# The products of a factorisation layer in a ring of batch tiles, in bunches that share a bank, with own banks for the key scores, and with three of four batch tiles split

## The chip, the cores and the metric

The kernel runs on one core of a Trainium2 chip. Engines are TensorE (PE, and PEld for its weight loads), VectorE (DVE), ScalarE (ACT), GpSimd (POOL) and the DMA queue of SyncE (SP). The metric is the device time in microseconds; every time below is of one execution or the median of three.

## The reference

A recommendation tower over a batch of 1024. For each sample, 50 rows of 300 numbers are gathered from embedding tables. Two attention heads (scores by a small layer, exp, softmax over the 50 rows) pool them, and a linear layer makes a vector h of 300 features. The costly part is the factorised cross layer: for all 44,850 pairs i<j of features, `h[i] * h[j] * (v[i]·v[j])` times a weight row `w7[pair]` of 300 numbers, summed over the pairs. Its sum and h go through a linear layer w8 to `out8` (300 numbers). Then 200 key scores `sum(label_embedding[b, k, :] * out8[b, :])` are taken for each sample, and a small perceptron (216, 512, 256, 1) gives one number for each sample. All data is float32.

## The kernel before

**Tiles and steps.** The batch is 8 tiles of 128 samples. The pairs are cut into 355 steps (KT) of 128 pairs: 60 "window" steps and 11 "left" steps in each of 5 groups. A step p belongs to every batch tile t that is active, `JOIN[t] <= p < JOIN[t] + 355`; up to four (NS) are active, each in a slot with its own accumulating PSUM bank. So one load of weights serves up to four batch tiles. A tile joins as soon as its attention is done, and the whole run is 1024 steps (NSTEP) and some 80 loops of key scores behind them.

**One step.** `features(p)` on PE spreads one feature over 128 partitions, one matmul of 128 columns for each active tile, into one of two PSUM banks (`ABANK + p % 2`); at left steps a second one goes into the bank MISC, and ACT copies it out (`left_rows`). `products(p)` on DVE multiplies it with the other features and the gate into `full` (L706, at left steps L700). `add(s)` on PE multiplies `full` with w7 into the accumulators.

**Whole and split.** In a whole step `add` takes `full` and w7 as float32 (L1167). From step FROM on, and with three or four tiles active, a step is split: ACT rounds the product to `crossH` (`high_part`, L910), POOL makes the rest `crossL` (`low_part`, L567), w7 is rounded and split in the same way (`high_weights` L919 on ACT; `low_weights` L573 on POOL, of every fourth pair L715 on DVE), and PE makes three float32r matmuls for each batch tile: H·wH and H·wL (L1156) and L·wH (L1160).

**Order.** Everything is in one order by a loop over s, written out for each engine. At s, PE issues features(s+6), then add(s), then units (transposes and small products of attention, joins, heads), then pooled rows of attention (L996, L999). DVE issues products(s+6), then a share of attention: 50 score instructions for each half tile (`scores`, L596), spread over BESIDE[n] steps, and in one of the last steps `maxima`, a chain of small instructions, with ScalarE's exponentials (L795, L803) before and behind it. When out8 of a tile is there, DVE has key scores instead (`key_scores`, L727), Z_RATE of them per step. `plan()` places the units and key scores.

**Who waits for whom.** features(p) waits for products(p-2), whose bank it takes. products(p) waits for features(p) and for its place in `full` (NF = 6 places of four tiles each): for add(p-6) where that step is whole, for low_part(p-6) where it is split. SP loads w7 a pair of steps at a time into a ring of 4 (WS), six steps ahead at most, and chunks of five keys into a ring of 5, in one queue. All key scores read out8 from one bank (OUT8), so out8 of tile t is computed (L1073, L1075) only behind the last key score of tile t-1. POOL also issues the gathers (L557).

Of the kernel before, what the change touches and what calls it, by code (L numbers as in the profile page):

```python
# [14 lines left out]
P = 128  # L15
# [28 lines left out]
for n_ in range(WIN):  # L44
    ORDER.append(("window", n_))
    if n_ % 5 == 4 and n_ // 5 < LEFT:
# [16 lines left out]
ZR = 5  # L63
Z_RATE = {4: 2.4, 3: 2.3, 2: 2.1, 1: 0.9, 0: 5.0}
# [87 lines left out]

def runs(s):
# [31 lines left out]

PAIR_BEGIN = [s for s in range(NSTEP) if s % KT % 2 == 0]
# [13 lines left out]

def split_steps(s):

    return SPLIT_SUM[s]
# [7 lines left out]
def on_pool(r):  # L211

    return r % (4 if len(active(PAIR_BEGIN[SPLIT_PAIRS[r]])) == NS else 4) != 0
# [8 lines left out]
def plan():  # L222


    taken, at = set(), {}

    def place(key, s):
        while s in taken or tile_of(s + 1 + LA)[1] == "left":
            s += 1
        taken.add(s)  # L230
        at[key] = s
        return s
# [10 lines left out]
    for t in range(1, BT):  # L243
        prev = BEFORE[t]
        s = max(split_at[t], END[prev] - LA if prev is not None else JOIN[t] - LA - 16)
# [3 lines left out]
        assert s < JOIN[t] - LA, (t, s, JOIN[t])  # L249
# [5 lines left out]
    while t < BT:  # L255
        if t not in fin and s >= END[t] + 1 and (t == 0 or s > zend[t - 1]):
            a = place(("fin", t, 0), s)
            fin[t] = a + 2
        if t in fin and s > fin[t]:
            credit = min(credit + Z_RATE[len(active(s + LA))], 8.0)  # L260
# [21 lines left out]

UNIT = {}
for key_ in [("tail", 0, u_) for u_ in range(H_UNITS)] + [("join", 0, u_) for u_ in range(JOINS)]:
    UNIT[key_] = len(UNIT)
for s_ in range(-LA, LOOPS):
    if s_ + LA < NSTEP and tile_of(s_ + LA)[1] == "left":
        UNIT["left", s_ + LA, 0] = len(UNIT)
    for key_ in UNITS_OF.get(s_, ()):
        UNIT[key_] = len(UNIT)  # L290
# [25 lines left out]
def build(nc, t_table, t_ids, t_offs, t_le, t_w7, t_vi, t_vj, t_att, t_w5, t_w6, t_w8, t_bias,  # L316
# [6 lines left out]
    with ctx:  # L323
# [36 lines left out]
        full = sb("full", [P, NF, NS * P])  # L360
# [106 lines left out]

        block = ctx.enter_context(nc.Block())

        @block.sync  # L470
        def _(sp):
# [65 lines left out]
        def _(pool):  # L537
# [24 lines left out]
            def low_part(p):  # L562
                n = len(active(p)) * P
# [3 lines left out]
                nc.gpsimd.tensor_tensor(crossL[:, p % NH, 0:n], full[:, p % NF, 0:n],  # L567
# [8 lines left out]
            for s in range(-LA, NSTEP):  # L576
# [3 lines left out]
                if s + LA < NSTEP and is_split(s + LA):  # L580
                    low_part(s + LA)

        @block.vector
        def _(dve):
# [101 lines left out]
            def products(p):  # L686
                c, kind, m = tile_of(p)
                dve.wait_ge(spread_i, p + 1)
                if p >= NF:
                    if is_split(p - NF):  # L690
                        dve.wait_ge(low, split_steps(p - NF))
                    else:
                        dve.wait_ge(summed, p - NF + 1)
# [3 lines left out]
                if kind == "left":  # L697
# [3 lines left out]
                        full[:, p % NF, cols(0, n)], ps[:, ABANK + p % 2, cols(0, n)],  # L701
                        gate[:, p % KT:p % KT + 1], bsel[:, left_count(p) % 2, cols(0, n)], ALU.mult, ALU.mult)
                else:
                    g = c + GROUPS * split_index(m)[0]
                    for n, at, w in runs(p):
                        last = nc.vector.scalar_tensor_tensor(  # L706
                            full[:, p % NF, cols(n, w)].rearrange("p (t b) -> p t b", b=P),
                            ps[:, ABANK + p % 2, cols(n, w)].rearrange("p (t b) -> p t b", b=P),
# [9 lines left out]
            def key_scores(t, a, b):  # L718
                for k in range(a, b):
# [5 lines left out]
                    if k % ZK == 0:  # L725
                        dve.wait_ge(le_in[c % ZR], (c // ZR + 1) * 16)
                    last = nc.vector.scalar_tensor_tensor(  # L727
                        le[:, c % ZR, k % ZK, :], le[:, c % ZR, k % ZK, :], 1.0, ps[:, OUT8, 0:EMB],
# [23 lines left out]
            for s in range(-LA, LOOPS):  # L752
                if s + LA < NSTEP:
                    products(s + LA)
# [3 lines left out]
                if beside(s):  # L758
                    n, i, size = beside(s)
                    if n < 2 * BT:  # L760
                        if i < size - 2:
                            scores(n, share(XT, size - 2, i))
                        if i == size - 3:
# [512 lines left out]
```

## Time and profile before

| | |
|---|---|
| time, three runs | 2114.89, 2123.12, 2123.4 us, median 2123.12 |
| profiled execution: time, span | 2125.27 us, 2123.5 us |
| PE busy | 1776.2 us (84%) |
| DVE busy | 1674.7 us (79%) |
| POOL busy | 1334.9 us (63%) |
| ACT busy | 848.0 us (40%) |
| mean granted TensorE clock | 0.936 |
| DMA | 473.24 MB, mean 223 GB/s |

The chain of waits gives PE 49%, DVE 25%, issue 14% and DMA 6% of the span, so neither engine alone sets the time, and the stages have to be read one by one. The steps of the schedule stand in the trace at these times, by counting the instructions of `add`: steps 0 to 126 (one active tile) at 110.4 to 260.1 us, 127 to 217 (two) to 444.8, 218 to 304 (three) to 696.1, 306 to 354 (four, split) to 799.4, 355 to 845 (three and four, split but for four single steps) to 1745.0, 846 to 953 (two) to 1886.5, 954 to 1023 (one) to 1959.2, and key scores and the last perceptron to 2123.5 us.

### The profile page before, as it was taken

What the parts mean: (1) busy time and instruction counts of PE and PEld (TensorE: products, weight loads), DVE (VectorE), ACT (ScalarE), POOL (GpSimd) and SP (SyncE); (2) the same over time, 40 slices, a digit from 0 to 9 for tenths busy, and PEclk for the clock granted to TensorE, in tenths of its full rate; (3) what the DMA queues carried; (4) which work ended last, traced back from release to release, by engine and by line L of the source; (5) the groups of instructions that cost most, each with busy time, mean ns of one, the idle gap of its engine ahead of it and who ended that gap; (6) DMA issues with size and microseconds to landing.
All of it is one profiled execution on the core that took longest, in us unless ns stands there. A gap on an engine that the chain in (4) does not pass through costs nothing.

```text
span 2123.5 us, 34710 instructions
## 1 busy us (share of the span) xinstructions
PE 1776.2 (84%) x10436; PEld 1467.2 (69%) x10436; DVE 1674.7 (79%) x6380; ACT 848.0 (40%) x2025; POOL 1334.9 (63%) x1163
## 2 busy tenths in 40 slices
PE   0488888889798999999999999999999999987021
PEld 0254555555565999889999999989999887664011
DVE  5588788788885447995499869969996997977977
ACT  3343434435442555545555555455455540000000
POOL 7746555656650898988799989869998970000000
PEclk9789999999999999999999999999999999999555
DMA  6567765655551346874278758758886897988976
GB/s 186 154 190 239 208 177 160 172 159 157 154 152 47 104 147 227 283 253 146 76 256 284 259 193 285 245 176 265 271 266 208 296 322 293 373 316 280 399 274 262
DMA packets 142630, 473.24 MB, mean 223 GB/s; under 512 B 21798, under 2 KB 22095, under 8 KB 142314
## 3 DMA queue, kind: packets, MB, share of 16 engines
q1 hardware_dynamic: 123242, 409.55, 57.4%
q0 software_dynamic: 19200, 61.47, 10.4%
q8 instruction: 84, 1.38, 0.3%
q14 instruction: 104, 0.85, 0.1%
HBM read 470.93 MB, written 0.00 MB: 222 GB/s over the span
## 4 chain that ended last, share of the span: by engine, by line
PE 49%; DVE 25%; issue 14%; DMA 6%; POOL 4%; ACT 3%; SPq 0%; DVEq 0%; POOLq 0%; ACTq 0%
PE ps L1167 15%; PE ps L1156 13%; DVE le L727 8%; PE ps L1160 6%; DVE full L706 6%; PE ps L1130 6%; DVE junkv L596 5%; DMA w<-in_w 5%; PE ps L999 2%; PE ps L1027 2%; PE ps L1095 2%; POOL crossL L567 2%; DVE w7L L715 2%; POOL x L557 1%; DVE full L700 1%
## 5 line engine op out<-in xcount | busy, mean ns | idle before, releaser
L567 POOL TENSOR_TENSOR crossL<-full,crossH 128x512 fp32r<-128x512 f32 (+1 forms) x536 | 654.4, 1240 | 171.2 <-ACT crossH L910 164.9
L706 DVE SCALAR_TENSOR_TENSOR full<-ps,gate,wins 128x512 f32<-128x512 f32 (+3 forms) x894 | 505.4, 569 | 253.1 <-PE ps L1130 150.0
L727 DVE SCALAR_TENSOR_TENSOR le<-le,ps 128x300 f32<-128x300 f32 x1600 | 656.7, 456 | 16.4 <-PE ps L1075 16.4
L1156 PE MATMUL ps<-w7H,crossH 128*128 128x300 f32 x1966 | 561.7, 304 | 18.3 <-DVE w7L L715 16.6
L1167 PE MATMUL ps<-w,full 128*128 128x300 f32 x1748 | 548.6, 439 | 16.5 <-DMA w<-in_w 16.2
L1156 PE MATMUL ps<-w7L,crossH 128*128 128x300 f32 x1966 | 555.8, 300 | 0.0
L910 ACT ACTIVATE crossH<-full 128x512 fp32r<-128x512 f32 (+1 forms) x536 | 319.7, 597 | 454.3 <-DVE full L706 366.9
L1130 PE MATMUL ps<-hT,pick 128*128 128x512 f32 (+3 forms) x1059 | 411.4, 394 | 81.0 <-DVE full L706 66.3
L557 POOL DMA_INDIRECT x<-in_table,idx x400 | 392.3, 981 | 125.9 <-issue 114.6
L1156 PEld LDWEIGHTS ps<-w7H,crossH 128*128 128x128 f32 x1966 | 369.7, 188 | 32.8 <-DVE w7L L715 23.5
L1156 PEld LDWEIGHTS ps<-w7L,crossH 128*128 128x128 f32 x1966 | 370.8, 189 | 14.7
L1167 PEld LDWEIGHTS ps<-w,full 128*128 128x128 f32 x1748 | 315.1, 198 | 85.1 <-DMA w<-in_w 20.1
L1160 PE MATMUL ps<-w7H,crossL 128*128 128x300 f32 x1966 | 358.1, 301 | 0.0
L596 DVE SCALAR_TENSOR_TENSOR junkv<-x,wv 128x300 f32<-128x300 f32 x800 | 333.9, 467 | 24.7 <-DMA x<-in_table,idx 21.7
L1130 PEld LDWEIGHTS ps<-hT,pick 128*128 128x128 f32 x1059 | 202.2, 193 | 200.0 <-DVE full L706 127.0
L573 POOL TENSOR_TENSOR w7L<-w,w7H 128x600 fp32r<-128x600 f32 x201 | 299.8, 1492 | 4.3 <-ACT w7H L919 3.7
L1160 PEld LDWEIGHTS ps<-w7H,crossL 128*128 128x128 f32 x1966 | 298.4, 188 | 0.0
L919 ACT ACTIVATE w7H<-w 128x600 fp32r<-128x600 f32 x269 | 186.8, 694 | 38.5 <-DMA w<-in_w 35.6
L787 ACT ACTIVATE junka<-x 128x300 f32<-128x300 f32 x400 | 180.8, 452 | 35.0 <-DMA x<-in_table,idx 22.6
L901 ACT ACTIVATE bsel<-ps 128x512 f32<-128x512 f32 (+3 forms) x159 | 72.8, 458 | 289.3 <-PE ps L1120 289.3
L700 DVE SCALAR_TENSOR_TENSOR full<-ps,gate,bsel 128x512 f32<-128x512 f32 (+3 forms) x159 | 92.8, 584 | 102.9 <-ACT bsel L901 72.2
L727 DVE DVE_READ_ACCUMULATOR le<-le,ps 128x1 f32 x1600 | 125.9, 79 | 0.0
(100 smaller groups left out, 929.6 us busy)
## 6 DMA issues: line engine op xcount, KB each, us to landing
le<-in_le SPq DMA_DIRECT2D x320, 750.0 KB, 4.6
w<-in_w SPq DMA_DIRECT2D x513, 300.0 KB
x<-in_table,idx POOLq DMA_INDIRECT x400, 3.3
stage<-in_pick SPq DMA_DIRECT2D x1, 1438.0 KB, 6.0
w<-in_w SPq DMA_DIRECT2D x2, 703.1 KB
h<-in_vi SPq DMA_DIRECT2D x1, 710.0 KB, 4.8
h<-in_vj SPq DMA_DIRECT2D x1, 710.0 KB, 6.6
wt<-in_wt SPq DMA_DIRECT2D x1, 512.0 KB
```

Source lines behind the costliest of these rows:

```text
L557: nc.gpsimd.indirect_dma_start(out=x[:, slot, t, 0:EMB], out_offset=None, in_=t_table, in_offset=bass.IndirectOffsetOnAxis(ap=idx[:, slot, ...
L567: nc.gpsimd.tensor_tensor(crossL[:, p % NH, 0:n], full[:, p % NF, 0:n], crossH[:, p % NH, 0:n].bitcast(f32), ALU.subtract).then_inc(low, 1)
L573: nc.gpsimd.tensor_tensor(w7L[:, r % HS, :, :], w7[:, m % WS, :, :], w7H[:, r % HS, :, :].bitcast(f32), ALU.subtract).then_inc(low_w7_pool, 1)
L596: last = nc.vector.scalar_tensor_tensor(junkv[:, 2 * ((t + slot) % 2) + head, :], x[:, slot, t, 0:EMB], 1.0, wv[:, head, 0:EMB], ALU.mult, ...
L706: last = nc.vector.scalar_tensor_tensor(full[:, p % NF, cols(n, w)].rearrange("p (t b) -> p t b", b=P), ps[:, ABANK + p % 2, cols(n, w)].r ...
L727: last = nc.vector.scalar_tensor_tensor(le[:, c % ZR, k % ZK, :], le[:, c % ZR, k % ZK, :], 1.0, ps[:, OUT8, 0:EMB], ALU.mult, ALU.mult, a ...
L910: nc.scalar.activation(crossH[:, p % NH, 0:n], full[:, p % NF, 0:n], ACT.Copy).then_inc(high, 1)
L919: nc.scalar.activation(w7H[:, r % HS, :, :], w7[:, m % WS, :, :], ACT.Copy).then_inc(high_w7, 1)
L1130: last = nc.tensor.matmul(ps[:, ABANK + p % 2, cols(n, w)].rearrange("p (t b) -> p t b", b=P), lhs, hT2[:, at, c, :], start=True, stop=True)
L1156: nc.tensor.matmul(ps[:, ACC + SLOT[t], 0:EMB], crossH[:, s % NH, cols(n, 1)], w, start=False, stop=False)
L1160: last = nc.tensor.matmul(ps[:, ACC + SLOT[t], 0:EMB], crossL[:, s % NH, cols(n, 1)], wh, start=False, stop=(s == END[t] - 1))
L1167: last = nc.tensor.matmul(ps[:, ACC + SLOT[t], 0:EMB], full[:, s % NF, cols(n, 1)], w7[:, m % WS, k, :], start=False, stop=(s == END[t] - 1))
```

## The change

- **A ring by batch tiles.** `full` is one ring of 24 places of one batch tile. A step takes as many places as it has active tiles (`FULL_AT`), and `products` waits for the `add` of the step that last held one of them (`FULL_FREE`), split or not.
- **Bunches.** As many steps as fit share one PSUM bank of features: four with one active tile, two with two, one with three or four (`BUNCH`). `features` waits for the products of the bunch two before, `products` for the features of its whole bunch.
- **Look-ahead.** The place of features and products is by `AHEAD`: 16 steps ahead with one active tile, 10 with two, 6 with three; the same 6 stands for four, but the rule that the `add` of the step that held the place is two steps back makes it 4. Steps at which a tile joins come at most 5 ahead. The second feature matmul of a left step and ScalarE's copy of it come 5 steps before its features (`LEFT_AHEAD`).
- **Three of four split.** `parted(s)` is min(active, 3): with four active tiles only the first three go through high_part and low_part, and the fourth is multiplied as float32 from `full`.
- **Own banks.** out8 of tiles 4 to 7 has the tile's own accumulator bank (`OUT_BANK`), and so doesn't wait for the key scores of the tile before. The attention's pooled rows move to the bank of OUT8.
- **w7.** The ring has 5 places, loads are up to 8 steps ahead, and a load waits for `summed` (the `add` of the pair that held the place) alone. With three active tiles every third pair's low weights are DVE's, not every fourth.
- **The plan.** FROM 305 becomes 334; JOIN, BESIDE and Z_RATE are other numbers; attention ends at step 352 instead of 316; `maxima` and the exponential behind it are a step later than the last scores. There are 1027 steps (NSTEP).

Evaluated with the constants of the diff, the schedule has:

| steps with | before | after |
|---|---|---|
| one active tile, before the others join / at the end | 127 / 70 | 129 / 53 |
| two | 91 / 108 | 93 / 108 |
| three, whole, and single whole steps later | 89 | 88 |
| four, whole | 3 | 28 |
| three, split | 178 | 232 |
| four, split | 358 | 296 |
| tile-steps split / whole | 1966 / 874 | 1584 / 1256 |
| steps whose tiles are not in evenly spaced slots, so that features and products of a window step take two instructions | 35 | 69 |
| key scores at steps of two / one / behind the last step | 203 / 81 / 332 | 228 / 138 / 270 |
| low weights on DVE, pairs | 68 | 77 |

The core of the diff:

```diff
-JOIN = [0, 127, 218, 305, 407, 491, 599, 669]
+JOIN = [0, 129, 222, 308, 405, 511, 619, 672]
-FROM = 305
-LA = 6
+FROM = 334
+AHEAD = {1: 16, 2: 10, 3: 6, 4: 6}
+AHEAD_IN = 5
+LEFT_AHEAD = 5
+LA = max(AHEAD.values())
-WS, HS = 4, 3
+WS, HS = 5, 3
-Z_RATE = {4: 2.4, 3: 2.3, 2: 2.1, 1: 0.9, 0: 5.0}
+Z_RATE = {4: 2.2, 3: 2.0, 2: 2.1, 1: 2.3, 0: 5.0}
-BESIDE = {2: 32, 3: 36, 4: 36, 5: 29, 6: 22, 7: 20, 8: 18, 9: 23, 10: 15, 11: 11,
-          12: 12, 13: 11, 14: 17, 15: 11, 16: 8, 17: 15}
+BESIDE = {2: 32, 3: 39, 4: 37, 5: 27, 6: 23, 7: 24, 8: 25, 9: 28, 10: 17, 11: 8,
+          12: 16, 13: 16, 14: 16, 15: 13, 16: 9, 17: 22}
-ACC, POOLED, ABANK, OUT8, MISC = 0, 3, 4, 6, 7
+ACC, ABANK, OUT8, POOLED, MISC = 0, 4, 6, 6, 7
+OUT_BANK = [OUT8 if t in BEFORE.values() else ACC + SLOT[t] for t in range(BT)]
+FULL_AT, FULL_FREE = [], []
+at_, holder_ = 0, [None] * (NF * NS)
+for s_ in range(NSTEP):
+    n_ = len(active(s_))
+    at_ = at_ if at_ + n_ <= NF * NS else 0
+    FULL_AT.append(at_)
+    FULL_FREE.append(max([h for h in holder_[at_:at_ + n_] if h is not None], default=None))
+    holder_[at_:at_ + n_] = [s_] * n_
+    at_ += n_
+for s_ in range(NSTEP):
+    if not BUNCH or active(s_) != active(s_ - 1) or (len(BUNCH[-1]) + 1) * len(active(s_)) > NS:
+        BUNCH.append([])
+    BUNCH[-1].append(s_)
+    BUNCH_OF.append(len(BUNCH) - 1)
+for bunch_ in BUNCH:
+    free_ = [FULL_FREE[p] + 2 for p in bunch_ if FULL_FREE[p] is not None]
+    come_ = [j - AHEAD_IN for j in JOIN if 0 < j <= bunch_[0]]
+    at_ = max([bunch_[0] - AHEAD[len(active(bunch_[0]))], ISSUE[-1] if ISSUE else -LA] + free_ + come_)
+    ISSUE += [at_] * len(bunch_)
+    MADE_AT.setdefault(at_, []).extend(bunch_)
+def parted(s):
+    return min(len(active(s)), NS - 1)
...
             def load_w7(n):
                 if n >= WS:
-                    if n - WS in SPLIT_PAIRS:
-                        r = SPLIT_PAIRS.index(n - WS)
-                        if on_pool(r):
-                            sp.wait_ge(low_w7_pool, low_counts(r)[0])
-                        else:
-                            sp.wait_ge(low_w7_dve, low_counts(r)[1])
-                    else:
-                        sp.wait_ge(summed, PAIR_END[n - WS] + 1)
+                    sp.wait_ge(summed, PAIR_END[n - WS] + 1)
...
             def products(p):
-                dve.wait_ge(spread_i, p + 1)
-                if p >= NF:
-                    if is_split(p - NF):
-                        dve.wait_ge(low, split_steps(p - NF))
-                    else:
-                        dve.wait_ge(summed, p - NF + 1)
+                dve.wait_ge(spread_i, BUNCH[BUNCH_OF[p]][-1] + 1)
+                if FULL_FREE[p] is not None:
+                    dve.wait_ge(summed, FULL_FREE[p] + 1)
...
             def features(p):
-                if p >= 2:
-                    pe.wait_ge(product, p - 1)
+                if BUNCH_OF[p] >= 2:
+                    pe.wait_ge(product, BUNCH[BUNCH_OF[p] - 2][-1] + 1)
...
                     wh, wl = w7H[:, r % HS, k, :], w7L[:, r % HS, k, :]
-                    for n, t in enumerate(tiles):
+                    for n, t in enumerate(tiles[parted(s):], parted(s)):
+                        nc.tensor.matmul(ps[:, ACC + SLOT[t], 0:EMB], full[:, ring(s, n, 1)], w7[:, m % WS, k, :],
+                                         start=False, stop=(s == END[t] - 1))
+                    for n, t in enumerate(tiles[:parted(s)]):
                         for w in (wh, wl):
...
             for s in range(-LA, LOOPS):
-                if s + LA < NSTEP:
-                    features(s + LA)
+                for p in LEFT_AT.get(s, ()):
+                    left_features(p)
+                for p in MADE_AT.get(s, ()):
+                    features(p)
                 if 0 <= s < NSTEP:
                     add(s)
```

## Rows read from the trace of the kernel before

**Rows 1.** Windows by stage: length, busy of each engine, PEclk, DMA share, GB/s.
```profile
110.40:260.10 149.70, 128.20 (x586) 75.39 (x585) 127.21 (x586) 64.88 (x243) 84.65 (x89) 0.92 0.72 214
260.10:444.80 184.70, 156.81 (x756) 102.56 (x757) 151.08 (x661) 73.03 (x266) 109.22 (x114) 0.92 0.61 170
444.80:702.30 257.50, 225.37 (x1103) 146.87 (x1102) 200.71 (x855) 106.94 (x376) 131.11 (x136) 0.95 0.46 128
...
799.40:1745.00 945.60, 918.46 (x6212) 875.37 (x6211) 789.58 (x2548) 489.76 (x861) 839.24 (x664) 1.00 0.72 239
1745.00:1886.50 141.50, 136.80 (x609) 99.45 (x608) 122.45 (x516) 9.76 (x27) 0.00 (x0) 1.00 0.91 342
1886.50:1959.20 72.70, 59.26 (x263) 38.75 (x262) 46.36 (x198) 6.12 (x21) 0.00 (x0) 0.96 0.80 270
1959.20:2123.50 164.30, 21.75 (x87) 17.44 (x87) 134.63 (x696) 5.74 (x18) 0.00 (x0) 0.53 0.80 311
```

**Rows 2.** Waits in 110.4 to 702.3 us: total us, times, longest.
```profile
ACT ew L803 <- DVE es L652: 65.8, 14, 4.9
PE ps L1130 <- DVE full L706: 65.4, 37, 6.0
DVE full L706 <- PE ps L1167: 61.7, 53, 5.5
...
PE ps L1130 <- DVE full L700: 7.4, 12, 5.5
```

**Rows 3.** Timeline of PE around one maxima: start, us, instructions, idle before.
```profile
349.60 1.17 PE L1167 MATMUL ps<-w,full 128*128 128x300 f32 x4
355.79 0.58 PE L1130 MATMUL ps<-hT,pick 128*128 128x256 f32 x1 [5.01 <-DVE full L706]
356.17 2.21 PE L1167 MATMUL ps<-w,full 128*128 128x300 f32 x4
```

**Rows 4.** Timeline of PE over one split step of four tiles.
```profile
759.86 0.39 PE L1130 MATMUL ps<-hT,pick 128*128 128x512 f32 x1
760.08 0.30 PE L1156 MATMUL ps<-w7H,crossH 128*128 128x300 f32 x1
...
761.74 0.40 PE L1130 MATMUL ps<-hT,pick 128*128 128x512 f32 x1
```

**Rows 5.** Timeline of PE over the adds of one whole step of four.
```profile
1395.70 2.18 PE L1167 MATMUL ps<-w,full 128*128 128x300 f32 x8
1397.72 0.49 PE L1060 MATMUL ps<-ident,h 128*128 128x128 f32 x3
```

**Rows 6.** Waits in 702.3 to 1745 us.
```profile
DVE full L700 <- ACT bsel L901: 69.3, 62, 3.4
...
PE ps L1156 <- DVE w7L L715: 16.6, 17, 2.8
```

**Rows 7.** Groups by line and shape: count, busy us, mean ns, idle before, releasers.
```profile
L567 POOL TENSOR_TENSOR crossL<-full,crossH 128x512 fp32r<-128x512 f32 x358 | 470.3, 1335 | 121.5 <-ACT crossH L910 116.8 <-PE ps L1160 1.1
L573 POOL TENSOR_TENSOR w7L<-w,w7H 128x600 fp32r<-128x600 f32 x201 | 299.8, 1492 | 4.3 <-ACT w7H L919 3.7 <-PE ps L1160 0.4
L567 POOL TENSOR_TENSOR crossL<-full,crossH 128x384 fp32r<-128x384 f32 x178 | 184.2, 1050 | 49.7 <-ACT crossH L910 48.1 <-PE ps L1160 0.8
L706 DVE SCALAR_TENSOR_TENSOR full<-ps,gate,wins 128x512 f32<-128x512 f32 x306 | 227.7, 745 | 89.7 <-PE ps L1130 77.3 <-PE ps L1167 12.2
L910 ACT ACTIVATE crossH<-full 128x384 fp32r<-128x384 f32 x178 | 93.3, 525 | 123.5 <-DVE full L706 97.9 <-DVE full L700 23.3 <-PE ps L1160 1.9
L706 DVE SCALAR_TENSOR_TENSOR full<-ps,gate,wins 128x128 f32<-128x128 f32 x195 | 67.2, 347 | 46.6 <-PE ps L1130 24.7 <-PE ps L1167 21.2
```

**Rows 8.** Timeline of DVE at the last tile's key scores.
```profile
2032.68 0.47 DVE L727 SCALAR_TENSOR_TENSOR le<-le,ps 128x300 f32<-128x300 f32 x1 [16.44 <-PE ps L1075]
...
2110.19 0.08 DVE L727 DVE_READ_ACCUMULATOR le<-le,ps 128x1 f32 x1
```

More of the change, by code:

```diff
@@ L225, in plan @@
     taken, at = set(), {}
+    lefts = {ISSUE[p] - LEFT_AHEAD for p in range(NSTEP) if tile_of(p)[1] == "left"}
     def place(key, s):
-        while s in taken or tile_of(s + 1 + LA)[1] == "left":
+        while s in taken or s in lefts:
             s += 1
@@ L280 @@
     UNITS_OF.setdefault(s_, []).append(key_)
+LEFT_AT = {}
+for p_ in range(NSTEP):
+    if tile_of(p_)[1] == "left":
+        in_ = max([UNIT_AT["join", t_, JOINS - 1] + 1 for t_ in active(p_) if t_ > 0], default=-LA)
+        LEFT_AT.setdefault(min(max(ISSUE[p_] - LEFT_AHEAD, in_, -LA), ISSUE[p_]), []).append(p_)
 UNIT = {}
@@ L286 @@
 for s_ in range(-LA, LOOPS):
-    if s_ + LA < NSTEP and tile_of(s_ + LA)[1] == "left":
-        UNIT["left", s_ + LA, 0] = len(UNIT)
+    for p_ in LEFT_AT.get(s_, ()):
+        UNIT["left", p_, 0] = len(UNIT)
     for key_ in UNITS_OF.get(s_, ()):
@@ L566, in low_part @@
                     pool.wait_ge(summed, p - NH + 1)
-                nc.gpsimd.tensor_tensor(crossL[:, p % NH, 0:n], full[:, p % NF, 0:n],
+                nc.gpsimd.tensor_tensor(crossL[:, p % NH, 0:n], full[:, ring(p, 0, parted(p))],
                                         crossH[:, p % NH, 0:n].bitcast(f32), ALU.subtract).then_inc(low, 1)
@@ L752, in _ @@
             for s in range(-LA, LOOPS):
-                if s + LA < NSTEP:
-                    products(s + LA)
+                for p in MADE_AT.get(s, ()):
+                    products(p)
                 for r, m in enumerate(SPLIT_PAIRS):
@@ L909, in high_part @@
                     act.wait_ge(pooled, 2 * BT * NXB)
-                nc.scalar.activation(crossH[:, p % NH, 0:n], full[:, p % NF, 0:n], ACT.Copy).then_inc(high, 1)
+                nc.scalar.activation(crossH[:, p % NH, 0:n], full[:, ring(p, 0, parted(p))], ACT.Copy).then_inc(high, 1)
             def high_weights(r):
@@ L1107, in unit, with left_features @@
                     top_unit(t, j)
+            def left_features(p):
+                c, kind, m = tile_of(p)
+                ready(UNIT["left", p, 0])
+                lhs = pick[:, WIN + (2 * m + 1) * P:WIN + (2 * m + 2) * P]
+                for n, at, w in runs(p):
+                    last = nc.tensor.matmul(ps[:, MISC, cols(n, w)].rearrange("p (t b) -> p t b", b=P),
+                                            lhs, hT2[:, at, c, :], start=True, stop=True)
+                last.then_inc(unit_mm, 1)
             def features(p):
@@ L1116, in features @@
                 if kind == "left":
-                    ready(UNIT["left", p, 0])
-                    lhs = pick[:, WIN + (2 * m + 1) * P:WIN + (2 * m + 2) * P]
-                    for n, at, w in runs(p):
-                        last = nc.tensor.matmul(ps[:, MISC, cols(n, w)].rearrange("p (t b) -> p t b", b=P),
-                                                lhs, hT2[:, at, c, :], start=True, stop=True)
-                    last.then_inc(unit_mm, 1)
                     lhs = pick[:, WIN + 2 * m * P:WIN + (2 * m + 1) * P]
@@ L1166, in add @@
                     for n, t in enumerate(tiles):
-                        last = nc.tensor.matmul(ps[:, ACC + SLOT[t], 0:EMB], full[:, s % NF, cols(n, 1)],
+                        last = nc.tensor.matmul(ps[:, ACC + SLOT[t], 0:EMB], full[:, ring(s, n, 1)],
                                                 w7[:, m % WS, k, :], start=False, stop=(s == END[t] - 1))
```

68 lines of the change are left out of this document (38 added, 30 removed).

## The prediction

> **What bounds the kernel now.** I read the windows by stage first, then the waits of two stretches, then single steps in the timeline. The windows [rows 1] show three kinds of stage. In the first three (steps 0 to 304) no engine is full: PE 0.85 to 0.88, DVE 0.78 to 0.85 of the stage, and the granted TensorE clock is 0.92, 0.92 and 0.95. In the middle (799.4 to 1745.0 us) PE is busy 918.46 of 945.60 us at full clock, and POOL 839.24. Behind it two tiles run at DMA share 0.91, one tile at low load everywhere (DVE 46.36 of 72.70), and the last 164.3 us are DVE's key scores.
>
> What makes the early stages loose is in the waits [rows 2]. Fourteen times ScalarE waits 4.7 us (65.8 / 14) for the chain of small instructions of `maxima`. While DVE is in it, PE comes to features(p), which wants products(p-2), and sits: 65.4 + 7.4 = 72.8 us, though adds of steps whose products are long there stand behind it in its queue. The reader sees one such place in [rows 3]: PE idle for 5.01 us, and then the same four records that took 1.17 us take 2.21. The clock has gone from 2.4 to 1.2 GHz. DVE, in turn, waits 61.7 us for adds, as in whole steps products(p) needs add(p-6), the add of the same loop.
>
> **Split against whole.** A split step of four starts again after 761.74 - 759.86 = 1.88 us; its spread takes 760.08 - 759.86 = 0.22, so a split tile costs (1.88 - 0.22) / 4 = 0.415 us [rows 4]. A whole tile costs (1397.72 - 1395.70) / 4 = 0.505 [rows 5]. So the fourth tile taken whole costs PE 0.09 us more: 296 steps x 0.09 = 27 us, all on the engine that bounds the middle.
> The Trainium skill (FP8 and Floating Point Precision, TensorE Precision Notes) says that true FP32 takes four passes through the array. Three reduced passes against four would give 0.415 x 4 / 3 = 0.553 and 41 us instead of 27, an estimate; here the row decides.
>
> **What the split gives back.** POOL's low part falls from 1335 to 1050 ns in four-tile steps [rows 7]. Before, POOL has 1.335 + 0.75 x 1.492 / 2 = 1.89 us for a step of 1.88; after, 1.61 for 1.97. It was near its limit, but PE was busy 97% of the middle, so I book nothing for it (bounds: 0 to 27, all of PE's idle time there).
>
> **Early stages (steps 0 to 354, before 799.4 - 110.4 = 689.0 us).** Stalls to be had: 72.8 us of waiting, and the low clock. A clock of 0.92 is half speed in 16% of the time: 0.16 x 149.7 + 0.16 x 184.7 + 0.10 x 257.5 = 79 us [rows 1], which cost half, 40. Together 112. With one tile PE may go on when DVE is up to eight steps late, with two tiles four, with three tiles two as before. DVE may run ahead by eight, two and two steps, where it was in lockstep. A burst of 5 us is some five one-tile steps, four two-tile steps, and more than two three-tile steps. I split the 112 by low-clock time: 75 in the one- and two-tile stages, 37 with three. DVE's own load (0.82 to 0.85) forbids that all goes, so I let half of the 75 and two thirds of the 37 stay: 62. Bounds: 20 and 112. Work: 124 more whole tile-steps and 133 fewer split ones by step 354, 62.6 - 55.2 = +7. Ten more products (347 ns [rows 7]) ahead of the first add, +3. So 689 - 112 + 7 + 62 + 3 = 649, **40 less**.
>
> **Middle (three and four tiles; before 491 steps, after 511).** By the prices above, before: 309 x 1.88 + 178 x 1.465 + 8 for four whole steps = 850; the rest, 96 us, is 0.195 per step (second spread at left steps, units, waits). After: 275 x 1.97 + 232 x 1.465 + 8 = 890, plus 511 x 0.195 = 100. Thirty-four more steps take two feature and product instructions (at most 0.35 us each, half of it taken): +6. Left rows five steps early take DVE's 69.3 us of waiting for `bsel` away, the w7 ring with one more place and two more steps of lead most of PE's 16.6 us for `w7L` [rows 6]; DVE does more low weights (77 pairs, not 68). I take -15 (bounds -35 and +10). The first chunk of keys is asked for at step 358 for key scores at 360: +4. Sum 985, **39 more**, of which 20 more steps are the larger part.
>
> **Two tiles (108 steps, before 141.5).** Twenty-five more key scores, 25 x 0.388 = 10 us on DVE, which was idle for 19; DMA share was 0.91 already, 342 / 0.91 = 376 GB/s full [rows 1]. Bytes after: 228 x 0.154 + 54 x 0.307 = 52 MB, 138 us. I take 143, **+1** (bounds 138, 152).
>
> **One tile (53 steps, before 72.7 for 70).** 138 key scores, 53.5 us, and 53 products of less than 0.35 make 70 us of DVE; DMA 138 x 0.154 + 27 x 0.307 = 29.5 MB, 78 us at 376 GB/s. A part is loaded ahead: 76, **+3**.
>
> **Tail (before 164.3).** Key scores stand (2110.27 - 2032.68) / 200 = 0.388 us apart, and the wait for the last out8 is 16.44 us [rows 8]. With its own bank that wait lies beside tile 6's key scores. After: 270 x 0.388 = 105, the 13.2 us behind the last one, and 1.5: 119.5, **45 less**.
>
> **Sum.** -40 + 39 + 1 + 3 - 45 = -42 (unrounded -41) from the profiled 2125.3 us: 2085 us. That execution lies 2 us above the median of the three runs, which I leave in: forecast **2085 us**, 1.8% below 2123.
>
> **Rivals.**
> *More is had (0.15).* The ring frees nearly all early stalls (20 stay instead of 62), and POOL's relief with the left rows takes another 10: 2085 - 42 - 10 = 2033, say 2040. For it: stalls sit at a few places and PE has 5 to 16 us of ready adds. Against: DVE is nearly as loaded.
> *Stalls stay (0.22).* A bunch is waited for two bunches back, and with three tiles that is the old distance; DVE's bursts of scores fill the rest. 90 of 112 stay: 2085 + 28 = 2113. For it: the longest waits are 5.5 to 6.0 us [rows 2].
> *Four tiles become short of lead (0.18), the slower end.* There products come 4 steps ahead, not 6. The path is DVE up to two steps late (4.0), product 0.745, high 0.525, low 1.050, and a pair's low weights 1.492 ahead of it on POOL [rows 7]: 7.8 us against 4 x 1.97 = 7.9. Past this point each such step waits; with key scores in DVE's queue 0.2 us a step x 296 = 59: 2085 + 59 = 2144. Against: DVE was only 83% busy in the middle, so it seldom is two steps late.
>
> **Chances.** Forecast (2065 to 2105) 0.45, then 0.15, 0.22, 0.18. What can be told from no change is 0.5%, about 10 us. Faster: 0.44 + 0.15 + half of the second = 0.70; same 0.14; slower 0.16. Range 2042 to 2132: early bounds -42 and +50 not reached in full, middle -20 and +25, and most of the second rival. By the four passes of the Trainium skill (same page) it would be 2099.
>
> **What would show it.** Right: clock of the first stages at 0.97 or more; PE's wait for products below 35 us before step 354; step 354 done near 759 us, step 865 near 1745; the wait for the last out8 gone; 119 us behind the last add; a four-tile step at 1.97 us. Wrong: waits of L1156 for `crossH` or `crossL` with four tiles; stalls of 5 us with low clock as before; one-tile steps at the end beyond 1.5 us.

## The result, and the profile after

The changed kernel takes 2040.55 us (median of 4 runs, 2030.55 to 2049.34), the kernel before 2121.09 on the same chips: ratio 0.9623, 95% interval 0.957 to 0.9677. That is 80 us, or 3.8%, where 38 us against its 2123 were forecast (1.8%). 2040.55 lies just below the stated range of 2042 to 2132. The profiled execution took 2030.55 us, span 2028.8, which is the fastest of the four and 10 us below their median. Stage times below are of this one execution, so they flatter the changed kernel by some 10 us in all.

The windows by stage of the changed kernel answer to [rows 1] (us, then busy of PE, PEld, DVE, ACT, POOL, then PEclk, DMA share, GB/s). The stages are steps 0 to 128 (one tile), 129 to 221 (two), 222 to 307 (three), 308 to 354 (four), 355 to 865 (three and four, split), 866 to 973 (two), 974 to 1026 (one), and what lies behind.

```profile
111.00:250.70 139.70, 116.21 (x582) 78.67 (x581) 122.31 (x576) 65.29 (x245) 82.65 (x87) 0.90 0.73 232
250.70:408.70 158.00, 146.07 (x739) 98.44 (x740) 134.97 (x585) 65.28 (x237) 99.07 (x100) 0.98 0.65 186
408.70:612.70 204.00, 193.67 (x959) 129.19 (x959) 182.96 (x782) 90.13 (x324) 133.60 (x139) 1.00 0.59 167
612.70:741.20 128.50, 126.14 (x660) 95.16 (x660) 66.78 (x198) 47.47 (x123) 43.36 (x40) 1.00 0.24 67
741.20:1702.00 960.80, 949.11 (x6085) 883.33 (x6083) 780.11 (x2570) 473.84 (x896) 771.39 (x683) 1.00 0.74 241
1702.00:1836.70 134.70, 133.80 (x619) 102.63 (x617) 130.90 (x568) 9.80 (x28) 0.00 (x0) 1.00 0.99 377
1836.70:1904.10 67.40, 52.29 (x197) 33.93 (x196) 60.66 (x299) 4.71 (x15) 0.00 (x0) 0.84 1.00 390
1904.10:2028.80 124.70, 23.24 (x88) 18.04 (x87) 110.53 (x570) 5.74 (x18) 0.00 (x0) 0.53 0.85 339
```

The early stages and not the end hold the largest share of the gain, and the middle, in which twenty more steps and a dearer fourth tile were to cost 39 us, costs 15:

| stage | before | forecast | after |
|---|---|---|---|
| steps 0 to 354 | 689.0 | 649 | 630.2 |
| middle, three and four tiles | 945.6 (491 steps) | 985 | 960.8 (511 steps) |
| two tiles | 141.5 | 143 | 134.7 |
| one tile | 72.7 (70 steps) | 76 | 67.4 (53 steps) |
| behind the last add | 164.3 | 119.5 | 124.7 |

The waits say what went. These are the changed kernel's in 111 to 612.7 us (total us, times, longest), against [rows 2]; L1187 are the feature matmuls (L1130 before), L758 and L752 the products (L706 and L700), L855 and L707 the exponential and the end of `maxima`.

```profile
ACT ew L855 <- DVE es L707: 58.1, 12, 5.2
...
PE ps L1187 <- DVE full L758: 9.4, 7, 3.2
```

The chain of `maxima` is as long as before (58.1 / 12 = 4.8 us). But PE now waits for products 10 us in all (9.4 for L758 and 0.7 for L752) instead of 73, 3.2 us at most instead of 6.0, and DVE has no wait for an add left among the groups (61.7 us before). In the whole of steps 0 to 354 the clock is low for 30.7 us, where it was 78.5.

What is left of the stalls has taken another way. ScalarE stands in its queue at the exponential, which waits for `maxima`, and the work that PE needs next from it stands behind: the copy `bsel` of a left step, or the pooled rows `q`. These are the two longest stalls of PE in steps 0 to 354, one wait of ScalarE just ahead of the first, and the clock of the stretch around it (the columns of the windows above):

```profile
147.79 0.48 PE L1169 MATMUL ps<-hT,pick 128*128 128x128 f32 x1 [8.17 <-ACT bsel L953]
221.57 0.85 PE L1073 MATMUL ps<-ident,q 128*100 128x128 f32 x3 [8.02 <-ACT q L859]
```

```profile
147.33 0.24 ACT L855 ACTIVATE ew<-es 128x50 f32<-128x50 f32 x1 [4.49 <-DVE es L707]
```

```profile
142.20:152.40 10.20, 4.61 (x12) 3.59 (x13) 8.77 (x46) 4.69 (x19) 0.00 (x0) 0.50 0.11 30
```

The stretch from 217.3 to 227.5 us, around the second, has PEclk 0.50 too. Both lie in the stage with one tile, and they are two thirds of the 30.7 us of low clock. In all PE waits 24.6 us for `q` (16.0) and `bsel` (8.6) in steps 0 to 354; before the change it had thirteen stalls there of 3.6 to 6.0 us for products, and one of 6.9 for another copy by ScalarE. No run of the changed kernel takes these waits away wholly.

One four-tile step of the middle, against [rows 4]: start, us, instructions. L1210 is the fourth tile as a whole product.

```profile
901.13 0.39 PE L1187 MATMUL ps<-hT,pick 128*128 128x512 f32 x1
901.36 0.67 PE L1210 MATMUL ps<-w,full 128*128 128x300 f32 x2
...
903.10 0.39 PE L1187 MATMUL ps<-hT,pick 128*128 128x512 f32 x1
```

903.10 - 901.13 = 1.97 us, the price that the prediction gave it.

### The profile page after: what moved, and what is told of

Same layout as the page of the kernel before. It is cut to its first block, busy times and chain, and to the rows that moved or that the text cites. A ratio compares the mean times of both kernels' runs of the same rounds, so it can differ in the third digit from the quotient of the medians.

```text
span 2028.8 us, 34004 instructions
## 1 busy us (share of the span) xinstructions
PE 1774.5 (87%) x10096; PEld 1458.6 (72%) x10096; DVE 1651.2 (81%) x6421; ACT 802.8 (40%) x2013; POOL 1211.4 (60%) x1142
## 4 chain that ended last, share of the span: by engine, by line
PE 66%; DVE 18%; issue 9%; DMA 2%; POOL 2%; ACT 1%; SPq 0%; DVEq 0%; ACTq 0%; POOLq 0%
PE ps L1214 18%; PE ps L1225 15%; PE ps L1218 9%; PE ps L1210 7%; PE ps L1187 7%; DVE junkv L651 5%; DVE le L779 5%; DVE full L758 4%; PE ps L1051 2%; PE ps L1149 2%; PE ps L1079 2%; POOL x L611 1%; PE ps L1169 1%; DMA w<-in_w 1%; DVE w7L L767 1%
## 5 line engine op out<-in xcount | busy, mean ns | idle before, releaser
L621 POOL TENSOR_TENSOR crossL<-full,crossH 128x384 fp32r<-128x384 f32 x528 | 544.0, 1040 | 265.8 <-ACT crossH L962 257.9
L758 DVE SCALAR_TENSOR_TENSOR full<-ps,gate,wins 128x512 f32<-128x512 f32 (+3 forms) x926 | 496.0, 555 | 249.7 <-PE ps L1187 247.2
L1225 PE MATMUL ps<-w,full 128*128 128x300 f32 x1920 | 566.2, 430 | 13.4 <-DMA w<-in_w 13.2
L1214 PE MATMUL ps<-w7H,crossH 128*128 128x300 f32 x1584 | 522.1, 346 | 6.9 <-DVE w7L L767 4.1
L962 ACT ACTIVATE crossH<-full 128x384 fp32r<-128x384 f32 x528 | 277.4, 526 | 455.8 <-DVE full L758 383.6
L1214 PE MATMUL ps<-w7L,crossH 128*128 128x300 f32 x1584 | 449.9, 300 | 0.0
L1187 PE MATMUL ps<-hT,pick 128*128 128x256 f32 (+3 forms) x1096 | 353.1, 371 | 10.5 <-DVE full L758 9.8
L1214 PEld LDWEIGHTS ps<-w7H,crossH 128*128 128x128 f32 x1584 | 298.8, 189 | 32.2 <-DVE w7L L767 7.5
L1214 PEld LDWEIGHTS ps<-w7L,crossH 128*128 128x128 f32 x1584 | 299.4, 189 | 19.2
L1218 PE MATMUL ps<-w7H,crossL 128*128 128x300 f32 x1584 | 304.2, 301 | 0.0
L1218 PEld LDWEIGHTS ps<-w7H,crossL 128*128 128x128 f32 x1584 | 245.1, 189 | 0.0
L1187 PEld LDWEIGHTS ps<-hT,pick 128*128 128x128 f32 x1096 | 196.9, 194 | 61.6 <-issue 24.4
L1210 PE MATMUL ps<-w,full 128*128 128x300 f32 x592 | 198.1, 416 | 0.0
L752 DVE SCALAR_TENSOR_TENSOR full<-ps,gate,bsel 128x512 f32<-128x512 f32 (+3 forms) x159 | 92.1, 579 | 45.0 <-PE ps L1187 44.5
```

The costliest lines, as they stand in the source:

```text
L621: nc.gpsimd.tensor_tensor(crossL[:, p % NH, 0:n], full[:, ring(p, 0, parted(p))], crossH[:, p % NH, 0:n].bitcast(f32), ALU.subtract).then_ ...
L758: last = nc.vector.scalar_tensor_tensor(full[:, ring(p, n, w)].rearrange("p (t b) -> p t b", b=P), ps[:, ABANK + BUNCH_OF[p] % 2, shared(p ...
L962: nc.scalar.activation(crossH[:, p % NH, 0:n], full[:, ring(p, 0, parted(p))], ACT.Copy).then_inc(high, 1)
L1187: last = nc.tensor.matmul(ps[:, ABANK + BUNCH_OF[p] % 2, shared(p, n, w)] .rearrange("p (t b) -> p t b", b=P), lhs, hT2[:, at, c, :], star ...
L1210: nc.tensor.matmul(ps[:, ACC + SLOT[t], 0:EMB], full[:, ring(s, n, 1)], w7[:, m % WS, k, :], start=False, stop=(s == END[t] - 1))
L1214: nc.tensor.matmul(ps[:, ACC + SLOT[t], 0:EMB], crossH[:, s % NH, cols(n, 1)], w, start=False, stop=False)
```

## The experiments

Sixteen kernels were run, each in three rounds beside the kernel before. Most undo one part in the changed kernel. In the table, "cost" is the median less 2040.55, and the last column has the stages of the profiled execution, counted by the instructions of `add` (steps 0-128, 129-221, 222-307, 308-354; middle; two tiles; one; rest). The changed kernel's stages are of its fastest execution, so the differences of the stages of another run add up to more than its cost: 28 us for e6 where the medians differ by 17, 24 for e12 where they differ by 19. What one stage lost is known to some us only.

| run | median | ratio to before, 95% | cost | stages |
|---|---|---|---|---|
| changed kernel | 2040.6 | 0.957-0.968 | | 139.7, 158.0, 204.0, 128.5; 960.8; 134.6; 67.4; 124.6 |
| e1 all four split | 2016.5 | 0.947-0.953 | -24 | 141.6, 158.1, 204.1, 126.0; 954.4; 133.7; 70.0; 122.5 |
| e2 look-ahead 6 | 2038.9 | 0.959-0.966 | -2 | 137.2, 162.1, 205.4, 128.6; 965.1; 135.4; 68.0; 125.2 |
| e3 bunches of one | 2054.3 | 0.965-0.971 | +14 | 143.2, 164.3, 206.5, 128.5; 972.8; 136.6; 64.8; 122.5 |
| e10 both of these | 2037.8 | 0.960-0.964 | -3 | 139.5, 160.7, 204.1, 128.5; 963.3; 134.9; 66.5; 124.2 |
| e11 and the lockstep | 2078.6 | 0.979-0.984 | +38 | 149.5, 170.8, 220.9, 129.0; 960.0; 136.8; 66.5; 124.7 |
| e12 maxima as before | 2059.3 | 0.970-0.975 | +19 | 138.8, 162.7, 218.5, 129.3; 965.7; 133.8; 70.1; 122.5 |
| e4 old plan | 2065.1 | 0.969-0.976 | +25 | 141.3, 170.1, 236.9, 109.3; 951.8; 134.1; 86.8; 122.9 |
| e5 w7 ring of 4 | 2046.4 | 0.963-0.969 | +6 | 138.5, 158.0, 203.9, 128.5; 977.9; 136.8; 68.6; 122.4 |
| e6 left rows late | 2057.4 | 0.968-0.974 | +17 | 138.3, 161.7, 205.6, 130.6; 977.2; 136.0; 72.0; 124.4 |
| e7 one bank | 2075.9 | 0.976-0.982 | +35 | 140.6, 158.0, 204.0, 128.5; 962.9; 139.7; 66.7; 159.6 |
| e8 old rate, one tile | 2041.2 | 0.961-0.967 | +1 | 139.5, 157.9, 204.1, 128.6; 962.3; 134.2; 46.2; 152.0 |

(The plan of e4 is the old one, so its stages are steps 0-126, 127-217, 218-304, 305-354, 355-845, 846-953, 954-1023.)

### Three of four split

e1 splits all four tiles again:

```diff
 def parted(s):
-    return min(len(active(s)), NS - 1)
+    return len(active(s))
```

> All four tiles of a split step are split, as before the change; the rest stays as in the changed kernel (2040.6 us). My ledger (the fourth tile whole costs the first engine 0.09 us a step and gives nothing back): 296 x 0.09 = 27 us faster, 2014. Rival (what POOL and ScalarE get back is worth more than that, as the middle stage came out at 961 us and not 985): POOL needs 1.89 us a step again where PE needs 1.88, four-tile steps stay at 2.05 us or over, 2040 to 2065. A look-ahead of only four steps would show as PE waiting for crossL at L1218.

2016.5 us: 24 us faster than the changed kernel, whose interval it clears (0.9465 to 0.953 against 0.957 to 0.9677). The median four-tile step falls from 1.981 to 1.891 us, by just the 0.09 of the price, and the mean from 2.078 to 2.002. So this part of the change costs time, as the ledger had it, and the rival that POOL's relief is worth more falls. POOL has its load back, as two windows over the same 260 us of the middle show (changed kernel, then e1):

```profile
905.00:1165.00 260.00, 259.13 (x1624) 238.07 (x1623) 187.63 (x588) 122.62 (x230) 194.36 (x175) 1.00 0.63 202
```

```profile
905.00:1165.00 260.00, 259.13 (x1799) 250.97 (x1798) 198.55 (x620) 137.46 (x240) 232.79 (x182) 1.00 0.65 210
```

POOL goes from 194 to 233 us of 260 busy, and PE is busy 259.13 us in both. Its counts (1799 against 1624) don't compare, as a split tile is three records and a whole one two; in steps, 134 begin in this stretch in e1 and 130 in the changed kernel. By the Trainium skill's four passes (FP8 and Floating Point Precision, TensorE Precision Notes) a whole tile would by an estimate have cost 0.415 / 3 = 0.138 us more than a split one; the steps say 0.09.

e13 and e14 look for more in the same kernel. e13 also has `Z_RATE` {4: 2.4, 3: 2.3}; e14 gives DVE the low weights of every fourth pair with three tiles (`== NS else 4`).

> All four tiles split, and key scores at the old rates of 2.4 and 2.3 with four and three tiles. If three-tile split steps are bound by DVE (product 0.611, key scores, low weights): more key scores there make them slower and fewer later; within 6 us of the 2016 us of all four split. If PE is last in them: the two-tile stage has 28 key scores fewer, 11 us of DVE, up to 8 us faster.

> All four tiles split, and with three tiles DVE takes the low weights of every fourth pair, not every third. If DVE is last in three-tile split steps: faster, 2008 to 2014 instead of 2016. If POOL is (1.05 + 0.75 x 1.49 / 2 = 1.61 us a step against 1.47 of PE): slower, 2020 to 2030.

2025.7 (0.953 to 0.958) and 2023.9 (0.9536 to 0.9604), neither faster than e1. By the ratios both are a little slower than e1 (0.9465 to 0.953); e14 ran on a chip on which the kernel before takes 2110.8 us and not 2120.5, so its microseconds hide it. More key scores early help nothing: the two-tile stage came out at 138.0 us, not shorter. In e14 three-tile split steps took 1.709 us in the mean, in e1 1.697. That fits POOL as the late one there but a difference of 0.012 does not show it.

### Look-ahead and bunches

e2 has `AHEAD = {1: 6, 2: 6, 3: 6, 4: 6}`, e3 a new bunch for each step, e10 both.

```diff
-    if not BUNCH or active(s_) != active(s_ - 1) or (len(BUNCH[-1]) + 1) * len(active(s_)) > NS:
+    if not BUNCH or active(s_) != active(s_ - 1) or len(BUNCH[-1]) > 0:
```

> Look-ahead of 6 steps with one and two active tiles in place of 16 and 10; bunches and ring stay. If the depth takes the early stalls away: the one- and two-tile stages go from 139.7 and 158.0 us back towards 152 and 180, low clock in them as before the change, some 30 us slower, 2070. Rival (the bunches and the free ring do it, and the schedule's wider spread of attention): within 8 us of 2040.

> Bunches of one step: features(p) waits for products(p-2) as before the change; look-ahead of 16 and 10 and the ring stay. If what stalled PE was the distance between features and the products whose bank they take: 5 us stalls at each maxima return with one and two tiles, clock 0.92 there, 30 to 40 us slower, 2070 to 2080. Rival (depth of look-ahead alone does it): within 8 us.

> Look-ahead of 6 and bunches of one step together; the ring by batch tiles stays, so products may still be made before the add of the same loop. If bunches work by themselves and depth is worth nothing: as bunches of one alone, 2050 to 2058. Rival (each covers for the other): 2070 or over, with stalls of 5 us at each maxima in the one- and two-tile stages.

2038.9, 2054.3 and 2037.8. Taking the depth away from the bunches costs nothing (e2), and taking both away costs nothing either: with six steps and single features the kernel is as fast as with 16, 10 and bunches. Only depth without bunches hurts, by 14 us. So bunches pay for a depth that brings nothing. What they do is visible in the traces: in e10 PE's stalls for products are back at 4.1 and 4.3 us in the one-tile stage, but the two behind ScalarE's exponential that took 8.2 and 8.0 us have become a single one of 5.0 for `q`. One wait is exchanged for another, behind the same burst of `maxima`. Both theories of e2 and e3 were too simple, and that of e10 (2050 to 2058) was refuted on the fast side. Of the early stages, only the two-tile one keeps 2 to 4 us from them (158.0 against 160.7 and 162.1).

### The ring

e11 is e10 and puts the lockstep back:

```diff
                 if FULL_FREE[p] is not None:
                     dve.wait_ge(summed, FULL_FREE[p] + 1)
+                if p >= 6 and len(active(p)) < NS and not is_split(p - 6):
+                    dve.wait_ge(summed, p - 6 + 1)
```

> As the run before (look-ahead 6, bunches of one), and with up to three active tiles products(p) also waits for add(p-6) where step p-6 is whole, which puts back the lockstep of the old six places. If the ring's slack for DVE is part of the early gain: 12 to 25 us slower than the run before. If DVE's 62 us of waiting for adds cost nothing: within 5 us of it.

2078.6 us, 41 more than e10 (expected 12 to 25). The three early stages take 541.2 us instead of 504.3. The waits in them (L1227 is the whole add, L1189 the features):

```profile
DVE full L760 <- PE ps L1227: 38.3, 47, 5.1
...
PE ps L1189 <- DVE full L760: 21.1, 27, 4.1
```

DVE's waits for adds are back, 38.3 us of the 61.7 of [rows 2], and PE's waits for products come with them (21.1 us; e10 has 14.0), with more low clock: PEclk is 0.97 in the three-tile stage, and 1.00 in the changed kernel. DVE's waits look like slack of an engine that isn't last, but they decide how far ahead it is when `maxima` comes. How far that can be is read from the order of the code: features(p) stands right ahead of add(p-6) in PE's queue, so without the lockstep products(p) can be made during that add and not only behind it. It is one add of lead, whatever number of places the ring has. e11 was run with single features and six steps; with bunches and depth the lockstep was not tried.

b1 puts the ring alone into the kernel before, with places of split steps still freed by the low part.

> The kernel before (2120 us) with the ring by batch tiles alone: look-ahead 6, single features, its own plan, banks, w7 ring and splitting stay; places of split steps come free with the low part as before. If the lockstep of DVE with the add of the same loop was the largest part of the early stalls: the steps up to 304 take 35 to 45 us less than 585.7, 2076 to 2086. Rival (the bursts of maxima stall PE as before and the ring only helps with them shortened): less than 15 us faster.

2092.4 us against 2110.8 of the kernel before on that chip, ratio 0.9869 to 0.9936: 18 us, less than the 35 to 45 expected. The stages tell why: 141.7 and 174.9 us with one and two tiles instead of 149.7 and 184.8, but 249.0 instead of 251.2 with three. With three tiles something else was late; b2 below tries the burst.

### The place of maxima

e12 moves `maxima` and the exponential back into the loop of the last scores:

```diff
-                        if i == size - 2:
+                        if i == size - 3:
                             maxima(n)
```

> maxima and the exponential behind it stand again in the same loop as the last scores; all else as in the changed kernel. If the shorter burst on DVE took stalls away: PE waits longer for products, some low clock returns with three tiles, 5 to 20 us slower, 2046 to 2060. Rival (the ring absorbs the burst anyway): within 5 us of 2040.

2059.3 us, 19 more, at the upper end of the expectation. The largest part lies with three tiles: 218.5 us instead of 204.0. The clock of that stage is 0.96 instead of 1.00, and PE waits for products up to 5.6 us again:

```profile
414.00:632.50 218.50, 199.60 (x960) 133.45 (x959) 184.42 (x785) 90.45 (x325) 134.29 (x140) 0.96 0.54 156
```

```profile
PE ps L1186 <- DVE full L758: 17.4, 9, 5.6
```

b2 is the kernel before with the ring and the later `maxima`.

> The kernel before with the ring, and with maxima and the exponential behind it a loop later. If both parts work as they did in the changed kernel: 15 to 20 us faster than the ring alone, 2058 to 2068, and about half of the low clock before step 305 gone. Rival (in the old plan the bursts overlap anyway): within 6 us of the ring alone.

2073.3 us, 0.9779 to 0.9862: 19 us less than b1, and its three-tile stage is 237.8 us. The two small edits give 37.5 us in the old kernel, with its old plan, banks and splitting. The ring and the shorter burst are each worth some 19 us there. Why they belong together is a reading and not shown: with three tiles the ring gives one add of lead, some 2.4 us, a burst of `maxima` is 4.8, and with the last scores in the same loop it is longer still.

### Left rows, w7 ring

e6 sets `LEFT_AHEAD = 0`, e5 `WS = 4`.

> The second feature matmul of a left step and the copy of it stand directly before the features again. DVE waits some 50 to 70 us for bsel again. If that holds PE up: 8 to 20 us slower. If DVE's waits there are slack of an engine that isn't last: within 5 us of 2040.

> The w7 ring has 4 places and its loads are at most 6 steps ahead again; they wait for the add of the pair that held the place. Theory (the later w7 loads made the irregular waits in the middle stage; with five places ScalarE's waits for w7 before L971 and PE's for w7L fell): waits of ScalarE for the w7 load 30 us or more again, three-tile split steps 1.70 us or more in the mean where they are 1.635, the middle stage 15 us or more longer, 2055 or over. Rival (they are only passed through by the chain, PE has lead enough): within 8 us of 2040.

e6 costs 17 us by the medians. Its profiled execution is 16 us longer in the middle, where three-tile split steps take 1.700 us instead of 1.635, and 4 to 5 us with two tiles early and with one tile at the end. Waits of e6 in 750 to 1725 us:

```profile
DVE full L752 <- ACT bsel L953: 87.5, 68, 5.2
```

DVE waits 87.5 us for the copied left rows again. Its low weights come late, and PE waits 12.1 us for them (4.1 in the changed kernel). e5's profiled execution has the 17 us in the middle too, and what [rows 6] had of `w7L` is back by another way: ScalarE waits for the load, POOL for ScalarE (12.0 us), PE for POOL.

```profile
ACT w7H L971 <- DMA w<-in_w: 59.6, 49, 6.0
...
PE ps L1214 <- POOL w7L L627: 8.9, 11, 4.9
```

The changed kernel has 2.7 us of the first. By the medians e5 costs only 6 us, and its interval (0.9625 to 0.9685) overlaps the changed kernel's, so its size stays uncertain.

### The end

e7 has `OUT_BANK = [OUT8] * BT`, e8 `1: 0.9` in `Z_RATE`.

> All tiles' out8 in one bank, so out8 of tile t is computed behind the last key score of tile t-1; 319 key scores behind the last step instead of 270. 49 x 0.388 = 19 us and the wait for the last out8, 16 us, on the tail; some 5 us back in the stages that have fewer key scores: 2040 + 30 = 2070. Rival (the key scores moved forward only displaced other work): under 2055.

> Key scores at one-tile steps at the old rate of 0.9 per step: 72 instead of 138 at the end's one-tile steps, 345 behind the last step instead of 270. Tail +75 x 0.388 = +29 us, one-tile stage 67.4 us back to 53 x 1.04 = 55: 2040 + 17 = 2057. If the one-tile stage was bound by DMA and not DVE, its gain is no larger than the DMA time of 66 x 154 KB at 400 GB/s = 25 us, so still 2044 or over.

e7 costs 35 us (30 expected). The last stage is 159.6 us instead of 124.6, and the one with two tiles 5 us longer too. e8 costs nothing, where 17 were expected. Its one-tile stage falls to 46.2 us and its end rises to 152.0 (us, engines, PEclk, DMA share, GB/s):

```profile
1837.90:1884.10 46.20, 40.12 (x196) 29.69 (x195) 34.17 (x161) 4.73 (x16) 0.00 (x0) 1.00 0.93 333
1884.10:2036.10 152.00, 20.82 (x87) 16.78 (x87) 137.65 (x710) 5.71 (x18) 0.00 (x0) 0.53 0.88 353
```

In the changed kernel the one-tile stage runs at DMA share 1.00 and 390 GB/s, and PE and DVE wait there for the loads (groups by line in 1838 to 1904 us: busy us, mean ns, idle before):

```profile
L779 DVE SCALAR_TENSOR_TENSOR le<-le,ps 128x300 f32<-128x300 f32 x128 | 50.6, 455 | 3.2 <-DMA le<-in_le 3.2
L1225 PE MATMUL ps<-w,full 128*128 128x300 f32 x103 | 41.3, 527 | 12.5 <-DMA w<-in_w 12.5
```
Key scores moved into that stage lengthen it by nearly as much as they shorten the end. So the own banks, not the rate, give the end's gain.

### The plan, and all parts undone

e4 has the old JOIN, BESIDE and FROM, e16 everything undone but three of four split and the freeing of places by `add`.

> JOIN, BESIDE and FROM of the kernel before (attention over 316 steps, splitting from step 305) in the changed kernel; ring, bunches, look-ahead, banks, key score rates, three of four split stay. If the mechanisms carry the gain: within 15 us of 2040. Rival (the plan's numbers carry the early gain, as attention gets 36 more steps): three-tile stage at 2.7 us a step or over instead of 2.37, 2065 or over.

> The changed kernel with every part undone but three of four split and the freeing of places by add: lockstep, single features, look-ahead 6, left rows directly ahead, four places for w7, one bank for out8, the old rates, plan and place of maxima. If nothing is missing from the account: the kernel before plus 27 us or so for the whole fourth tile in 358 steps (358 x 0.088 = 32), 2135 to 2160. Under 2125 would mean that splitting three of four gives something back, over 2170 that parts hinder each other.

e4 costs 25 us. With the three-tile stage at 2.723 us a step instead of 2.372 this is as the rival had it: steps 0 to 354 take 657.6 us instead of 630.2. Attention spread over 36 more steps gives more of PE's work for each burst of DVE's; that is argued, as e4 changes JOIN, BESIDE and FROM at once.

e16 takes 2171.9 us, 61 over the kernel before (2110.8 on that chip; ratio 1.0218 to 1.0316) and above the expected 2135 to 2160. Its profiled span is 46.8 us over that of [rows 1]. Of these, 19 us lie in the middle, as the fourth tile's price in 309 steps would have (28), and 12 in steps 305 to 354, where 49 steps with it explain 4. Most of the other 8 is one stall: ScalarE waits 8.7 us for a load of w7, POOL waits for ScalarE, PE waits 4.2 us for POOL's `w7L` up to 779.3 us, and PEclk is 0.76 in the 10.7 us behind it. In e16 a load waits for `add` in a ring of four places, where the kernel before waited for the low weights. That fits as the reason, and is something e16 did not undo, but no run separates it. Another 14 us lie in steps 0 to 304, where the low clock lasted longer than before the change, and for these I have no cause. So undoing the parts does not lead back to the kernel before: some difference in how the units are placed, or the lockstep as written for e11, costs more than the original order did. This stays open. It also says that the costs in the table don't add up to the gain: the parts lean on each other.

## Why the prediction was right or wrong

The sign, most places and the price of the fourth tile were right, and the size was half: 38 us were forecast and 80 measured. Two terms carry the miss, what stays of the early stalls and what the left rows and the w7 ring give in the middle. By its own steps:

**Price of the fourth tile: right.** 0.09 us a step, 27 us forecast, 24 measured by e1, the step at 1.97 us. The bet that POOL's relief gives nothing back held nearly: four-tile steps wait 0.097 us in the mean in the changed kernel and 0.111 in e1, which is 4 us.

**Early stages: the term was mis-sized.** Of 112 us of stalls and low clock the prediction let 62 stay. What was left of these two is 10 us of waits for products and about 15 for 30.7 us of low clock. With 25 for the 62 the sum would give 612 us; measured were 630. The 18 between them are the wait for ScalarE, which the prediction had at nothing: 24.6 us for `q` and `bsel` behind the exponential, of which the kernel before had 1 us. It also keeps two thirds of the low clock that is left. The sign that the prediction gave, a clock of 0.97 or more in the first stages, came with two tiles and three (0.98, 1.00) and not with one (0.90, before 0.92).

The reason for the 62 was wrong as well. It weighed how late DVE may be (bunches, 8, 4 and 2 steps) and took the three-tile stage as unchanged there. Undoing bunches and depth together costs nothing (e10). What counted was that DVE may be ahead of the add at every tile count (e11, 41 us), and how long the burst is. The moved `maxima` and the wider spread of attention stand in the list of the change, and the prediction priced neither: 19 us (e12) and 25 us (e4). The argument "DVE's own load forbids that all goes" was wrong: DVE ran at 0.85 and 0.90 of the two- and three-tile stages, and PE at 0.92 and 0.95.

**Middle: the -15 for left rows and the w7 ring was mis-sized.** Bounds were -35 and +10; undoing them costs 16 and 17 us in the middle's profile, near the bound. The reasoning treated DVE's 69.3 us of waiting as slack. In three-tile steps DVE carries product, key scores and low weights in 1.6 us, so it is slack only between bursts. With -33 the sum gives 967, and 961 were measured; with the 6 us that the medians give for the w7 ring it gives 978. The steps say the same. Both sides of the prediction's sum had 1.465 us and a rest of 0.195 for a split step of three, and what it really took, waits included, fell from 1.76 us in the mean to 1.64: 27 us over 232 steps. A split step of four rose by 0.05 us in the mean (2.02 to 2.07), where its median rose by the 0.09. The +4 for the first chunk and the +6 for doubled instructions are below what the runs can tell.

**Two tiles and one tile: the bound was right, what was laid on it was not.** The stages ran at DMA share 0.99 and 1.00, with 377 and 390 GB/s where 376 was assumed. But they moved 134.7 x 0.377 = 51 MB and 67.4 x 0.390 = 26.3 MB, not 52 and 29.5. The 3.2 MB that lack in the second are about what the rings hold at its start, worth 8 us; the prediction had allowed 2. In the first it had put 5 us on top of the 138 of the bound, for nothing.

**Tail: right in kind.** 119.5 forecast, 124.7 measured; e7 puts the own banks at 35 us. The 5 us are work left over. The plan has 270 key scores behind the last step, but DVE comes late to it and does 285 behind PE's last add (570 records, two for each), and 15 x 0.388 = 5.8. The kernel before shows the same, with 346 of them where the plan has 332. DVE waits for a chunk only 0.6 us there.

**Rivals.** "More is had" (0.15, 2040) has the measured number, in part by luck. Its ring did free more of the early stalls than the forecast had, and the left rows did give more in the middle. But it had 607 us for steps 0 to 354, where 630 were measured, and it counted on POOL's relief, which gives 4 us at most; the early plan, the place of `maxima` and the DMA-bound stages, which made up for it, it did not name. "Four tiles become short of lead" did not come: L1218 has no wait for `crossL`, and PE was busy 949 of 961 us in the middle. "Stalls stay" was refuted by the clock, 1.00 with three tiles; only with one tile did it stay low.

## What to carry to other kernels

A wait of the engine that isn't last can still be what stalls the last one. If the two take turns in bursts, ask how far each may run ahead when it has time, not only how late it may be, and count the lead against the longest burst. Count it by the order of the queues too: places in a buffer give no lead beyond the instruction that stands ahead. And look for who else waits for the burst. Here ScalarE did, in order, and what PE needed from it stood behind, so the longest stalls that remain come from the same burst by a third engine. Price every edit that moves a burst, also the two-line ones: here moving `maxima` by one loop gave 19 us, and the whole fourth tile lost 24. And a change made of many parts is best taken apart afterwards. One of its parts lost 24 us, and without it the kernel takes 2016.5 us, 5% under the kernel before and the fastest of all that were run.

## What the runs showed of the hardware

- After PE had been idle for 5 us the clock was at 1.2 GHz, and the same adds took 2.21 us instead of 1.17 [rows 3]. With these stalls gone the clock was 1.00 in the three-tile stage, and with them back (e12) 0.96. The Trainium skill (TensorE: Matmul & The Clock Gate, HAM oscillation) says that waits for transfers between bursts of matmuls throttle the array again. The trace agrees, with another engine's burst as what is waited for: PE idle for 8.17 us up to 147.79 us in the changed kernel, and PEclk 0.50 from 142.2 to 152.4.
- Key scores and w7 loads together were moved at 377 to 390 GB/s at DMA share 0.99 to 1.00, in the two stages of the changed kernel behind step 865. Key scores moved between such a stage and the next cost what they gain (e8).
- A float32 product of 128x128 by 128x300 costs PE 0.505 us [rows 5], three float32r products 0.415 [rows 4], and in the same kernel the difference of the median step is 0.090 us (1.981 and 1.891).
